# Rounded operands for the maxima, 32x32 mask tiles, and a stationary centring matrix in a two-layer attention kernel

**Trace summary.** The page is one execution under the profiler, slowest core; times in us unless marked ns, Lnnn a source line. Parts: engine busy times, 40 slices in busy tenths (PEclk is TensorE's granted clock), DMA queues, the critical chain, the costliest instruction groups (busy, mean ns, idle before and its releaser), DMA issues. The chain is left out here.

```text
span 675.0 us, 13485 instructions; the slowest of 8 cores (669.5 to 675.0 us)
## 1 busy us (share of the span) xinstructions
PE 616.5 (91%) x4634; PEld 447.3 (66%) x4634; DVE 459.3 (68%) x1509; ACT 373.8 (55%) x1019; POOL 347.1 (51%) x607
## 2 busy tenths in 40 slices
PE   2889999999999999999999999779998999989763
PEld 1778888886677777777777777556675466666452
DVE  4544455448799999999999999716866634553422
ACT  1212323334788888888888898368654532422200
POOL 2450211115699999999999999704854200021300
PEclk9989999997999999999999999979999999996965
DMA  7120001000000000000000000012000000000000
GB/s 202 35 54 17 1 1 32 1 1 0 2 1 2 1 1 1 2 1 2 0 1 2 1 1 1 1 48 61 20 1 1 1 2 1 3 2 9 9 8 9
DMA packets 11192, 9.16 MB, mean 14 GB/s; under 512 B 3061, under 2 KB 10614, under 8 KB 11126
## 3 DMA queue, kind: packets, MB, share of 16 engines
q1 hardware_dynamic: 10624, 8.29, 4.3%
q10 hardware_dynamic: 502, 0.02, 0.0%
HBM read 7.77 MB, written 0.52 MB: 12 GB/s over the span
## 5 line engine op out<-in xcount | busy, mean ns | idle before, releaser
L863 POOL TENSOR_TENSOR r_scale<-r_spread,minus_half 128x2 f32<-128x2 f32 x240 | 169.2, 705 | 32.4 <-DVE r_spread L983 20.2
L60 DVE BATCH_NORM_STATS2 r_bn<-r_h 128x6 f32<-128x256 f32 x240 | 103.7, 432 | 9.2 <-ACT r_h L926 3.7
L926 ACT ACTIVATE r_h<-r_h 128x256 f32<-128x256 f32 x240 | 98.4, 410 | 0.0
L869 POOL TENSOR_SCALAR r_h<-r_h,r_scale 128x128 f32<-128x128 f32 x210 | 78.8, 375 | 0.0
L965 DVE TENSOR_SCALAR r_h<-r_h,r_scale 128x128 f32<-128x128 f32 x240 | 73.4, 306 | 1.6 <-POOL r_scale L863 1.6
L906 PE MATMUL c_gate<-ffn_w,r_hT 128*128 128x128 f32 x384 | 68.3, 300 | 0.0
L906 PEld LDWEIGHTS c_gate<-ffn_w,r_hT 128*128 128x128 f32 x384 | 50.0, 190 | 11.5
L983 DVE TENSOR_SCALAR r_spread<-r_bn 128x2 f32<-128x2 f32 x240 | 51.5, 215 | 0.1
L2162 DVE TENSOR_REDUCE t_top<-t_maxima 128x4 f32<-128x1024 f32 (+1 forms) x24 | 29.4, 1225 | 32.1 <-PE t_maxima L1310 32.0
L83 POOL TENSOR_TENSOR rstd<-var,minus_half 128x2 f32<-128x2 f32 x24 | 17.5, 730 | 56.4 <-DVE var L77 56.4
L2520 POOL TENSOR_TENSOR t_u_rstd<-t_u_var,minus_half 128x8 f32<-128x8 f32 x4 | 6.7, 1669 | 69.0 <-DVE t_u_var L2239 69.0
(11 more groups left out here) (344 smaller groups left out, 1554.4 us busy)
## 6 DMA issues: line engine op xcount, KB each, us to landing
g_adj<-in_adj SPq DMA_DIRECT2D x8, 256.0 KB, 3.3
t_adj<-in_adj SPq DMA_DIRECT2D x8, 256.0 KB, 2.7
x<-in_x SPq DMA_DIRECT2D x8, 128.0 KB, 7.0
g_w<-in_conv SPq DMA_DIRECT2D x1, 576.0 KB, 10.8
g_w<-in_conv SPq DMA_DIRECT2D x1, 512.0 KB, 8.5
out<-x SPq DMA_DIRECT2D x4, 128.0 KB, 1.8
g_w<-in_wih SPq DMA_DIRECT2D x1, 384.0 KB, 11.3
w_late<-in_w_late SPq DMA_DIRECT2D x1, 322.0 KB
```

The costliest lines, as they stand in the source:

```text
L60: return dve.bn_stats(six, two_tiles.rearrange("p t d -> p d t"))
L863: pool.tensor_tensor(scale[:, g, :], spread[:, g, :], c["minus_half"][:, 0:TG], ALU.pow)\
L869: pool.tensor_scalar(h[:, g, a, :], h[:, g, a, :], scale[:, g, a:a + 1], 1.0, ALU.mult, ALU.mult)\
L926: act.activation(h[:, g, :, :], h[:, g, :, :], ACT.Silu).then_inc(silu_done, 1)
```

**Starting point.**

| what | value |
|---|---|
| median of 3 runs | 677.43 us |
| the profiled execution, and its span on the slowest core | 677.29 us, 675.0 us |
| TensorE (PE), VectorE (DVE), ScalarE (ACT), GpSimd (POOL) busy | 616.5, 459.3, 373.8, 347.1 us |
| 460 to 500 us: PE, DVE, ACT, POOL busy | 39.45, 28.87, 27.11, 27.39 us |
| 660 to 675 us: PE busy, granted clock | 4.82 us, 0.50 |
| copy of 128x256 from PSUM on ACT (L1923), near the end | 0.57 us |
| activation of 128x1024 from PSUM on ACT (L1885), mean | 1021 ns |

**Computes.**

```python
x = x + _L0_gnn_ref(_layernorm(x), adj, ...)   # convolution, messages, gates
x = x + _L0_ffn_ref(_layernorm(x), ...)        # 30 dependent steps
x = x + _L1_gnn_ref(_layernorm(x), adj, ...)   # graph attention, 4 heads of 32
x = x + _L1_ffn_ref(_layernorm(x), ...)        # below

def _L1_ffn_ref(x, ...):                       # 4 heads (n), 4 experts (e), d = 32
    sx = jnp.einsum('bsh,ndh->bnsd', x, hl_w) + hl_b[None, :, None, :]
    q = jnp.einsum('bnsd,neod->bneso', sx, wq)
    k = jnp.einsum('bnsd,nod->bnso', sx, wk)
    v = jnp.einsum('bnsd,nod->bnso', sx, wv)
    scores = jnp.einsum('bnesd,bntd->bnest', q, k) * d ** 0.5 + causal
    att = jax.nn.softmax(scores, axis=-1)
    qkv = jnp.einsum('bnest,bntd->bnesd', att, v)
    ...
    gs = jax.nn.softmax(jnp.einsum('bnsf,nef->bnse', out, gate_w) + gate_b[None, :, None, :], axis=-1)
    mixed = jnp.einsum('bnsed,bnse->bnsd', out.reshape(b, nh, s, ne, d), gs)
    resid = sx[jnp.arange(nh), jnp.arange(nh)]
    hn = layernorm(mixed + resid, ln_g, ln_b)
    ...                                        # fx = hn by token; two masked layers of 32x32
    hx = layernorm(hx + fx, fnorm_g, fnorm_b)
    fout = hx.reshape(b, s, h)
    fg = jax.nn.softmax(fout @ fgate_w.T, axis=-1)
    return (fout.reshape(b, s, nh, d) * fg[..., None]).reshape(b, s, h)
```

**Change tried.** The maxima's products read copies of q and k that ScalarE has rounded (`qu`, `ku`, type F32R); the scores that enter the softmax still use the f32 ones. Both masks are stored by blocks of 32 rows and added in tiles of 32x32 instead of by a product with the whole identity. The gate weights are widened, and both layers' outputs mixed, with the weights stationary and 256 columns moving. Mixing has the centring matrix stationary, so its output comes out transposed: ScalarE copies it to SBUF and TensorE turns it back. In the layers `f0` and `f1` change places. `degrees` turns the degree rows with a transpose instead of multiplying them by `head_row`. The first normalisation of the graph attention goes from ScalarE to VectorE, and the lists of steps of all engines are put in a new order (left out below).

```diff
-    pool.affine_select(out=below[:, :], in_=below[:, :], compare_op=ALU.is_ge, fill=MASKED, base=0,
-                       pattern=[[-1, P]], channel_multiplier=1).then_inc(masks, 1)
-
-    pool.affine_select(out=above[:, :], in_=above[:, :], compare_op=ALU.is_ge, fill=MASKED, base=0,
-                       pattern=[[1, P]], channel_multiplier=-1).then_inc(masks, 1)
+    pool.affine_select(out=below[0:HD, :, :], in_=below[0:HD, :, :], compare_op=ALU.is_ge, fill=MASKED, base=0,
+                       pattern=[[HD, P // HD], [-1, P]], channel_multiplier=1).then_inc(masks, 1)
+
+    pool.affine_select(out=above[0:HD, :, :], in_=above[0:HD, :, :], compare_op=ALU.is_ge, fill=MASKED, base=0,
+                       pattern=[[-HD, P // HD], [1, P]], channel_multiplier=-1).then_inc(masks, 1)
...
+            for name in ("below", "above"):
+                for h in range(1, H):
+                    dve.tensor_copy(c[name][h * HD:(h + 1) * HD, :, :], c[name][0:HD, :, :]).then_inc(ones_done, 1)
...
+    qu, ku = sb("qu", [P, 2, E, N], F32R), sb("ku", [P, 2, N], F32R)
     top, topT = sb("top", [P, J, H, E]), sb("topT", [P, 2, J * P], BF16)
-    outT, prodT = sb("outT", [P, 2, J, E, P]), sb("prodT", [P, J, E, P])
+    outT, prodT = sb("outT", [P, 2, J, E, P]), sb("prodT", [P, E, J, P])
+    mixT, mix2T = sb("mixT", [P, N]), sb("mix2T", [P, N])
...
-                last = pe.matmul(f1[:, j * H:(j + 1) * H], degT[:, i % 2, j * P:(j + 1) * P], head_row[:, :],
-                                 start=True, stop=True)
+                last = pe.transpose(f1[:, j * P:(j + 1) * P], degT[:, i % 2, j * P:(j + 1) * P], ident[:, :])
...
+            pe.wait_ge(s["ku_ready"], b + 1)
+            pe.wait_ge(s["qu_ready"], b + 1)
             for e in range(count):
                 for k in range(2):
                     h = 2 * pair + k
                     pe.matmul(p_m[:, k, e * width:(e + 1) * width],
-                              qT[rows(h), b % 2, start + e, to * P:(to + 1) * P], kv[rows(h), b % 2, 0, 0:width],
+                              qu[rows(h), b % 2, start + e, to * P:(to + 1) * P], ku[rows(h), b % 2, 0:width],
                               start=e == 0, stop=False, tile_position=(h * HD, 0), skip_group_check=True)
 
-            for k in range(2):
-                last = pe.matmul(p_m[:, k, :].rearrange("p (e c) -> p e c", e=count)[:, :, width - P:width],
-                                 ident16[:, :],
-                                 below[:, :].rearrange("p (o c) -> p o c", o=1).broadcast_to([P, count, P]),
-                                 start=False, stop=True, skip_group_check=True)
+            for i in range(P // HD):
+                for k in range(2):
+                    h = 2 * pair + k
+                    last = pe.matmul(p_m[rows(i), k, :].rearrange("p (e c) -> p e c", e=count)[:, :, width - P:width],
+                                     ident16[rows(h), rows(h)],
+                                     below[rows(h), i:i + 1, :].broadcast_to([HD, count, P]),
+                                     start=False, stop=True, tile_position=(h * HD, i * HD), skip_group_check=True)
...
             if frm == to:
-                for h in range(H):
-                    pe.matmul(p_t[:, h, :].rearrange("p (e c) -> p e c", e=E), ident16[:, :],
-                              above[:, :].rearrange("p (o c) -> p o c", o=1).broadcast_to([P, E, P]),
-                              start=True, stop=False, skip_group_check=True)
+                for i in range(P // HD):
+                    for h in range(H):
+                        pe.matmul(p_t[rows(i), h, :].rearrange("p (e c) -> p e c", e=E), ident16[rows(h), rows(h)],
+                                  above[rows(h), i:i + 1, :].broadcast_to([HD, E, P]), start=True, stop=False,
+                                  tile_position=(h * HD, i * HD), skip_group_check=True)
...
         def widen_gates(b):
             pe.wait_ge(s["gateT_ready"], b + 1)
-            for j in range(J):
-                for e in range(E):
-                    last = pe.matmul(p_t[:, 2 + j, e * P:(e + 1) * P], to_head[:, e, :], gateT[:, j * P:(j + 1) * P],
-                                     start=True, stop=True)
+            for e in range(E):
+                last = pe.matmul(p_t[:, 2 + e // 2, (e % 2) * N:(e % 2 + 1) * N], to_head[:, e, :], gateT[:, :],
+                                 start=True, stop=True)
             last.then_inc(s["wide_psum"], 1)
 
         def mix(b):
             pe.wait_ge(s["prod_ready"], b * 2 + 2)
             pe.wait_ge(s["heads_ready"], B_HEAD)
+            for e in range(E):
+                pe.matmul(f0, centre[:, :], prodT[:, e, :, :], start=e == 0, stop=False, skip_group_check=True)
+            pe.matmul(f0, centre[:, :], resid[:, :], start=False, stop=True, skip_group_check=True)\
+              .then_inc(s["mix_psum"], 1)
+
+        def turn_mix(b):
+            pe.wait_ge(s["mixT_ready"], b + 1)
             for j in range(J):
-                for e in range(E):
-                    pe.matmul(f0[:, j * P:(j + 1) * P], prodT[:, j, e, :], centre[:, :], start=e == 0, stop=False,
-                              skip_group_check=True)
-                last = pe.matmul(f0[:, j * P:(j + 1) * P], resid[:, j * P:(j + 1) * P], centre[:, :], start=False,
-                                 stop=True, skip_group_check=True)
+                last = pe.transpose(f1[:, j * P:(j + 1) * P], mixT[:, j * P:(j + 1) * P], ident[:, :])
             last.then_inc(s["u_psum"], 1)
 
         def turn_fx(b):
             pe.wait_ge(s["unit_ready"], b + 1)
             for j in range(J):
-                last = pe.transpose(f1[:, j * P:(j + 1) * P], flat(unit[:, j * H:(j + 1) * H, :]), ident[:, :])
+                last = pe.transpose(f0[:, j * P:(j + 1) * P], flat(unit[:, j * H:(j + 1) * H, :]), ident[:, :])
             last.then_inc(s["fx_psum"], 1)
 
         def first_layer(b):
             pe.wait_ge(s["fx_ready"], b + 1)
-            pe.matmul(f0, w_fc[:, 0, :], fxT[:, :], start=True, stop=True).then_inc(s["fc1_psum"], 1)
+            pe.matmul(f1, w_fc[:, 0, :], fxT[:, :], start=True, stop=True).then_inc(s["fc1_psum"], 1)
 
         def second_layer(b):
             pe.wait_ge(s["fc1n_ready"], b + 1)
-            for j in range(J):
-                part = f1[:, j * P:(j + 1) * P]
-                pe.matmul(part, bias3_fc2, c["ones3"][:, :], start=True, stop=False, skip_group_check=True)
-                last = pe.matmul(part, w_fc[:, 1, :], fc1n[:, j * P:(j + 1) * P], start=False, stop=True,
-                                 skip_group_check=True)
-            last.then_inc(s["fc2_psum"], 1)
+            pe.matmul(f0.rearrange("p (j d) -> p j d", j=J), bias3_fc2,
+                      c["ones3"][:, :].rearrange("p (o n) -> p o n", o=1).broadcast_to([3, J, P]), start=True,
+                      stop=False, skip_group_check=True)
+            pe.matmul(f0, w_fc[:, 1, :], fc1n[:, :], start=False, stop=True, skip_group_check=True)\
+              .then_inc(s["fc2_psum"], 1)
 
         def mix_layers(b):
             pe.wait_ge(s["fc2_ready"], b + 1)
+            pe.matmul(f1, centre[:, :], fxT[:, :], start=True, stop=False, skip_group_check=True)
+            pe.matmul(f1, centre[:, :], fc2m[:, :], start=False, stop=True, skip_group_check=True)\
+              .then_inc(s["mix2_psum"], 1)
+
+        def turn_layers(b):
+            pe.wait_ge(s["mix2T_ready"], b + 1)
             for j in range(J):
-                for k, source in enumerate((fxT, fc2m)):
-                    last = pe.matmul(f0[:, j * P:(j + 1) * P], source[:, j * P:(j + 1) * P], centre[:, :],
-                                     start=k == 0, stop=k == 1, skip_group_check=True)
+                last = pe.transpose(f0[:, j * P:(j + 1) * P], mix2T[:, j * P:(j + 1) * P], ident[:, :])
...
+            act.activation(ku[:, b % 2, :], a0, ACT.Copy).then_inc(s["ku_ready"], 1)
...
+        def round_q(b):
+            act.wait_ge(s["q_psum"], b + 1)
+
+            after(act, s["max_psum"], (b - 1) * 6)
+            act.activation(qu[:, b % 2, :, :].rearrange("p e n -> p (e n)"), p_m[:, :, :].rearrange("p a n -> p (a n)"),
+                           ACT.Copy).then_inc(s["qu_ready"], 1)
...
+        def keep_mix(b):
+            act.wait_ge(s["mix_psum"], b + 1)
+
+            after(act, s["u_psum"], b)
+            act.activation(mixT[:, :], f0, ACT.Copy).then_inc(s["mixT_ready"], 1)
...
+        def normalise(i):
+
+            after(dve, s["xT_psum"], i - 1)
+            for j in range(J):
+                t = batch(i) * J + j
+                last = dve.tensor_scalar(xn[:, i % 2, j, :], x[:, t, :], c["rstd"][:, t:t + 1],
+                                         c["shift"][:, t:t + 1], ALU.mult, ALU.add)
+            last.then_inc(s["xn_ready"], 1)
...
-        def weigh_outputs(b, j):
+        def weigh_outputs(b, k):
             dve.wait_ge(s["wide_psum"], b + 1)
 
-            after(dve, s["u_psum"], b)
```

(349 more changed lines are left out.)

435 lines of the change are left out of this document (201 added, 234 removed).

**Estimate beforehand.** The prediction took TensorE to bound the kernel from 500 to 600 us, with waits between small steps in the last 75 us. It summed 677.5 - 18.5 - 2 + 5 + 1 - 1 = 662 us, range 651 to 671 us.

**After the run.** The changed kernel takes 660.5 us (median of 4 runs, 660.2 to 662.96) against 677.28 us before (4 runs on the same chip).

The account below looks back on a forecast made before the run.

Parts of the forecast that it names:

- That TensorE bounds the stretch: From 500 to 600 us TensorE was taken as the limit, busy for 94.97 of 100 us at full clock.
- freed time reaches the end: Of the maxima's products, 18.5 us come off TensorE, nearly all where it is the limit.
- Rounding was forecast to take 18.5 us off TensorE: Maxima's products over 24 rounds: from 26.8 us in plain f32 to 8 us in all, 18.5 us off TensorE.
- The term that was mis-sized: One round of maxima on TensorE: from 1.12 us to about 0.35, rounded 256-column products starting 0.11 us apart.
- two other small things: First normalisation on VectorE and the mask copies: with the new order about minus 1 us.
- The slower case that I named: Freed TensorE time becomes waits in the softmax loop, tail pays for copies at half clock: 682 us; chance of slower 0.09.
- Masks, forecast at 2 us: Both masks added in 32x32 tiles on TensorE: a gain taken as 2 us.
- undecided between 0 and 6: Whether column tiles of one row group run together decides between nothing and some 6 us for both masks.
- Mixing, forecast at plus 5 us: Mixing's added ScalarE copy and two transposes, with uncovered steps in the tail: plus 5 us.
- The count of columns: Mixing and widening stream the same number of columns as before, so merging them saves almost nothing.
- three or four copies and turnings lie uncovered in the tail: In the tail three or four of mixing's copy and transpose steps are uncovered: with the transposes plus 5 us.
- its copy forecast at minus 17.5: Rounding q puts a ScalarE copy ahead of each batch's first maxima, plus 1 us, beside minus 18.5 for the products.

**Why the prediction was right in the time and wrong in the terms.**

The main cause of the measured 16 us is the rounding of the maxima's operands, on a TensorE that was busy for 95 of 100 us where they run. With the new order and the rounding, and masks and mixing as before, the kernel took 662.2 us (ratio 0.9778); with the new order and nothing else 676.72 us (0.9983). The difference is 13.9 us.

Below, "at full clock" is the span of a core times its mean granted clock, averaged over cores and executions: an estimate of the time with the clock's falls taken out. It went from 645.1 us before to 624.9 us after.

**That TensorE bounds the stretch and that freed time reaches the end** held. It is busy for 95.21 of 100 us from 500 to 600 us in the changed kernel as well, 26 us of its work have left the last stretch, and from 440 us to the end it is idle for 32.3 us where it was for 31.9.

**Rounding was forecast to take 18.5 us off TensorE and took 12.6.** The term that was mis-sized is a round. The forecast had it fall from 1.12 us of f32 products to about 0.35, from rounded products 0.11 us apart with two row tiles side by side. The four products of 256 columns hold TensorE for 0.43 us, start to start, where the f32 ones hold it for 1.07. Over the 24 rounds their busy time went from 26.8 to 14.2 us. The two pairs of products start 0.2 us apart, and the mask tiles 0.2 us after the second pair: the last products run out before tiles of another shape begin. Where the next tiles have the same shape, they start 0.07 us after the first ones.

By the Trainium skill ("TensorEngine Tiling (Array Packing)", Key Properties) a change of tiling mode drains the engine. The trace agrees, with that 0.2 us against 0.07.

The Trainium skill also gives true f32 four passes ("FP8 and Floating Point Precision", TensorE Precision Notes). The trace agrees for products with the whole array: with 256 columns, f32 ones start 0.43 us apart (four in 1.73 us) and rounded ones, elsewhere in the kernel, 0.11. In the short groups of the maxima the ratio is 2.5, as part of the short group is that running out.

**The order, which I put with two other small things at minus 1 us,** is worth 1 us alone (676.72 us). With the rounding the two do not simply add up: in the order of before, the rounding alone gave 670.23 us, 7.3 us instead of 13.9. The slower case that I named, freed time turning into waits, is not what happens there. From 440 us to the end the rounding adds 2.3 us of idle time to TensorE in the old order and 2.0 us in the new one. What differs is the clock. The mean granted clock goes from 0.959 to 0.954 with the rounding in the old order, and from 0.955 to 0.957 in the new one; from 500 to 570 us it was 0.95 on six of eight cores in the one and 1.00 on all in the other. At full clock the rounding is worth 12.1 us in the old order and 11.6 in the new, and the order 4.5 us without it and 4.0 with it: there they do add up. This is read from the clocks of all executions; no kernel was run that holds the clock, so why it falls in one order and not in the other stays open.

**Masks, forecast at 2 us, show nothing on the slowest core:** with them undone the kernel took 660.95 us. I took the gain on TensorE as undecided between 0 and 6, and it is at the upper end. Tiles of one row group do run together: sixteen tiles of 512 columns hold TensorE for 0.38 us where four products with the whole identity hold it for 0.96. All lower masks went from 7.8 to 5.6 us, all upper ones from 7.7 to 3.3. Of these 6.6 us, 4.0 show at full clock and 2.1 on the typical core; the granted clock was 0.959 without the tiles and 0.955 with them. The step that failed is that the sum took what leaves TensorE as leaving the kernel, whatever the clock does.

The Trainium skill's page "TensorE: Matmul & The Clock Gate" (Measured speedup vs the span model) has sixteen tiles in parallel too.

**Mixing, forecast at plus 5 us, did not show as a cost.** With the mixing turned back, in the same order of steps, three executions took 660.11, 661.33 and 665.46 us: by the ratios 0.7 us more than the changed kernel, give or take 3.4. At full clock the two differ by 0.1 us, and of the kernels without the new masks the one with the new mixing and the one without it both stand at 629.0 us. The count of columns held: at full clock the products take about 2.3 us in either form. The step that failed is that three or four copies and turnings lie uncovered in the tail. In the last batch the changed kernel waits 0.93 us for ScalarE's copy, but it starts the products 0.99 us after the layer ahead of them, where the form without copies starts them 1.76 us after. What a list made for the direct form would give was not tried, so the mixing's own price stays open; in this order it is not 5 us.

So 662 us was met because errors cancelled: the rounding, with its copy forecast at minus 17.5, gave 13.9; masks and mixing together, forecast at plus 3, gave minus 1.2 (0.9778 to 0.9761, inside the intervals); the order gave 1.1. That is 16.2 us against 15.5 forecast, and that the two errors are of one size is luck. The clock was not in the sum.

**Where the rest went:** on the typical core the changed kernel is 3.3 us faster than the one without the new masks and mixing (654.3 against 657.6 us), at full clock 4.1 us; on the slowest only 1.1 us (659.0 against 660.1). Without them all eight cores of the profiled execution kept a granted clock of 1.00 from 500 to 570 us; with them three had 0.93, that is 10 us at 1.2 instead of 2.4 GHz, and those three are the slowest (654.5, 657.7, 658.8 us; the others 648.8 to 651.6). Half of 10 us is 5 us. What makes these cores and not the others fall was not isolated; that the clock is the loss is read from the spans, and no kernel was run that holds it.

**What to carry to other kernels.**

Where an engine is full, find the operands that need not be exact: a maximum that only keeps an exponential in range can be taken from rounded ones, and it was worth 14 us here, in a kernel with its steps put in a new order. Beside each time, work out the span times the granted clock: by the times alone the rounding seemed to gain 7 us in one order and 14 in the other, and the mask tiles nothing, where at full clock they were worth 12, 12 and 4 us. Price a short group of matmuls by its start-to-start time with its neighbours in the timeline, not by columns: part of it is the last product running out, which neither fewer passes nor more tiles shorten.

**What was not expected of the hardware.**

Eight or sixteen 32x32 tiles of one group start together, and a group of eight with 256 columns holds TensorE as long (0.23 us) as two full-array products of the same length, where a full-array product follows.

The granted clock fell in a stretch where TensorE was nearly full. Between 500 and 570 us the longest wait of TensorE in the changed kernel is 1.90 us, for ScalarE's exponentials, on each of the eight cores. On core 6 it ends at 516.63 us, and the clock falls within it; on core 1 it ends at 511.16 us, and the clock stays:

```profile
505.00:510.00 5.00, 4.46 (x43) 2.89 (x43) 4.42 (x10) 2.40 (x7) 3.37 (x5) 1.00 0.00 0
510.00:515.00 5.00, 4.73 (x67) 2.65 (x66) 4.43 (x15) 3.86 (x5) 3.88 (x6) 1.00 0.01 3
515.00:520.00 5.00, 3.37 (x40) 2.07 (x40) 2.85 (x8) 3.56 (x6) 3.71 (x5) 0.61 0.00 0
516.63 0.61 PE L1344 MATMUL t_scores<-t_topT,pick 32*128 32x128 bf16 x16 [1.90 <-ACT t_weights L1923]
...
505.00:510.00 5.00, 4.25 (x65) 2.25 (x63) 4.46 (x14) 4.34 (x5) 4.09 (x6) 1.00 0.02 3
510.00:515.00 5.00, 3.84 (x58) 1.87 (x58) 3.91 (x9) 4.64 (x9) 3.36 (x5) 1.00 0.00 0
511.16 0.40 PE L1344 MATMUL t_scores<-t_topT,pick 32*128 32x128 bf16 x16 [1.90 <-ACT t_weights L1923]
...
516.55 0.40 PE L1338 MATMUL t_scores<-t_topT,pick 32*128 32x128 bf16 x16 [1.65 <-ACT t_weights L1907]
```

The first four lines are core 6 of the changed kernel, the next three core 1. On cores 2 and 7 the clock fell within that wait too, or 0.1 us behind it. The last line is core 6 of the kernel with the rounding and the new order alone: there the wait is 1.65 us, and on none of the eight cores did the clock fall at it. With the mixing undone the wait is 1.90 us, and the clock fell at it on five cores; with the masks undone it is 1.65 us, and the clock fell on two, within 2 us of its end. So the wait is longer where the mask tiles are in, and the clock fell there on 8 of 16 cores against 2 of 16; that the longer wait is the reason is not shown. Neither the busy share nor the wait alone tells which core keeps its clock.
